# Local attention layers: unrolled loops, the token shift done on chip by TensorE and evictions, rotary halves joined on VectorE

**Profile.** How to read it: one execution, slowest core, us unless ns; L and a number is a source line. 1 busy time by engine, 2 the same in 40 slices (tenths; PEclk the granted TensorE clock), 3 DMA queues, 4 the chain that set the end, 5 groups by cost and what they waited for, 6 DMA issues and landing times. The chain is left out here.

```text
span 4470.0 us, 63793 instructions
## 1 busy us (share of the span) xinstructions
PE 3399.2 (76%) x20672; PEld 2455.3 (55%) x20672; DVE 2306.8 (52%) x6203; ACT 1518.3 (34%) x3734; POOL 252.7 (6%) x356
## 2 busy tenths in 40 slices
PE   5699999746865995899599388548353928899879
PEld 4577777644863793344378268537332924444434
DVE  1466666315633753576475266433462445556455
ACT  2333333424532552255255145312111212245412
POOL 1100000010000000000000000021202020001100
PEclk8899999878987998799799789878676959989789
DMA  5100000050000000000100000016301714400034
GB/s 159 41 2 4 2 4 0 11 179 7 5 9 22 1 7 6 14 1 1 30 3 7 23 4 6 8 61 200 103 3 64 204 36 93 97 1 1 4 81 110
DMA packets 122499, 180.44 MB, mean 40 GB/s; under 512 B 47304, under 2 KB 93128, under 8 KB 117704
## 3 DMA queue, kind: packets, MB, share of 16 engines
q1 hardware_dynamic: 113832, 160.70, 12.9%
q0 software_dynamic: 7424, 16.86, 1.2%
q10 hardware_dynamic: 1056, 0.52, 0.0%
HBM read 148.86 MB, written 20.53 MB: 38 GB/s over the span
## 5 line engine op out<-in xcount | busy, mean ns | idle before, releaser
L162 PE MATMUL ps<-ident,xn 128*128 128x128 f32 x272 | 68.2, 428 | 472.1 <-DVE xn L143 280.9
L1143 PE MATMUL ps<-arena 32*128 32x512 f32 (+3 forms) x1024 | 328.6, 595 | 10.0 <-DVE arena L1326 5.0
L1157 PE MATMUL ps<-arena 32*128 32x512 f32 (+3 forms) x1024 | 328.3, 581 | 9.8 <-ACT arena L1275 9.6
L162 PEld LDWEIGHTS ps<-ident,xn 128*128 128x128 f32 x272 | 50.1, 219 | 487.4 <-DVE xn L143 295.4
L759 PEld LDWEIGHTS ps<-arena 128*128 128x128 f32 x2048 | 262.3, 192 | 97.1 <-issue 95.9
L1275 ACT ACTIVATE arena<-ps 128x512 f32<-128x512 f32 (+3 forms) x384 | 199.1, 549 | 273.5 <-DVE ps L1362 139.2
L2537 ACT ACTIVATE arena<-arena 128x192 f32<-128x192 f32 x512 | 226.5, 444 | 171.1 <-DVE arena L2673 171.1
L851 ACT ACTIVATE arena<-ps,arena 128x512 f32<-128x512 f32 x256 | 176.0, 688 | 315.1 <-DVE arena L927 313.8
L2356 PEld LDWEIGHTS ps<-ident,arena 128*128 128x128 f32 x2048 | 237.4, 192 | 56.6 <-DVEq L2636 45.4
L2356 PE MATMUL ps<-ident,arena 128*128 128x128 f32 x2048 | 240.6, 276 | 28.1 <-DVEq L2636 23.0
L733 PE MATMUL ps<-arena 128*128 (+1 forms) x512 | 259.6, 594 | 0.0
(11 more groups left out here) (301 smaller groups left out, 6744.2 us busy)
## 6 DMA issues: line engine op xcount, KB each, us to landing
arena<-in_l_w SPq DMA_DIRECT2D x80, 512.0 KB, 4.5
arena<-gates_dram SPq DMA_DIRECT2D x64, 512.0 KB, 6.5
arena<-in_l_w SPq DMA_DIRECT2D x48, 514.0 KB, 4.6
arena<-slots_in SPq DMA_DIRECT2D x32, 256.0 KB, 3.0
arena<-in_l_w SPq DMA_DIRECT2D x34, 192.0 KB, 2.4
slots_out<-arena SPq DMA_DIRECT2D x20, 260.0 KB, 5.5
arena<-arena SPq DMA_DIRECT2D x68, 64.0 KB, 2.2
slots_in<-arena POOLq DMA_DIRECT2D x16, 256.0 KB, 9.4
```

The source lines that it names most:

```text
L1143: pe.matmul(k.ps[:, MAX_BANKS[mm % len(MAX_BANKS)], 0:cols], b["q"][group(j), g, bt * SEQ + t * P:bt * SEQ + (t + 1) * P], b["k"][group(j) ...
L1157: o = pe.matmul(k.ps[:, bank, first:SEQ], b["k"][group(j), g, bt * SEQ + t * P:bt * SEQ + (t + 1) * P], b["q2"][group(j), it % 2, first:SE ...
```

**Old kernel.**

- time, median of 3: 4480.43 us
- profiled execution: its own time: 4471.79 us
- its span: 4470.0 us
- mean granted clock of TensorE: 0.867 of full speed
- busy: PE, DVE, ACT, POOL: 3399.2, 2306.8, 1518.3, 252.7 us
- first call, first layer: last norm before the shift (L143) from: 1002.8 us
- projection (L2342) from: 1042.4 us
- projection stage, starts of the last rotation product (L2635): 1120.75, 1126.90, 1133.04 us
- end of the lengths (L2506) to the next L2635: 1123.78 to 1126.90 us
- attention (L2379) from: 1151.5 us
- copy of the low halves for the second shift (L2727) at: 1308.6 us
- second norm (L130) from: 1340.5 us
- end of the layer (memset L2754): 1392.7 us
- PE busy in 1037 to 1151, clock: 103.14 of 114 us, 0.98
- PE busy in 1151 to 1288, clock: 127.43 of 137 us, 0.96

**Computes.**

```python
# inside reference(): one of four pairs of blocks; x is (4, 512, 128), float32
x = x + 0.5 * _L1_ffn_ref(_layernorm(x), ...)      # first call of the local layers
x = x + _L1_attn_ref(_layernorm(x), ...)
x = x + 0.5 * _L1_ffn_ref(_layernorm(x), ...)      # second call, same weights

# _L1_ffn_ref: DEPTH = 2 of these layers, HEADS = 8, DIM_HEAD = 64, WINDOW = 64, QK_SCALE = 8
def shift_token(t):
    t1, t2 = jnp.split(t, 2, axis=-1)
    t2 = jnp.pad(t2, ((0, 0), (1, 0), (0, 0)))[:, :-1]
    return jnp.concatenate([t1, t2], axis=-1)
def _layer(x, wqkv, qs, ksc, wo, lg, lb, w1, b1, w2, b2):
    h = shift_token(x)
    q, k, v = jnp.split(h @ wqkv, 3, axis=-1)      # 8 heads of 64 each
    q, k = l2norm(q) * qs, l2norm(k) * ksc
    q, k = rotary_xpos(q, k)       # q * cos * scale + rotate_half(q) * sin * scale; k with 1 / scale
    o = local_attention(q, k, v)   # each query sees itself and the 64 keys before it; softmax
    x = x + o @ wo
    h = shift_token(x)
    h = (h - mu) / jnp.sqrt(var + 1e-05) * lg + lb
    a, g = jnp.split(h @ w1 + b1, 2, axis=-1)
    return x + (a * gelu(g)) @ w2 + b2
```

**Modification.**

- The loops of the local layers are written out over all 16 tiles and 32 half tiles, and the FFN over its 12 steps.
- First shift: TensorE transposes y itself; ScalarE evicts features 0 to 63 of each group to xT, VectorE features 64 to 127 one column further, and clears the first column of each sequence. The projection reads xT; the staging copy into hs is gone.
- Second shift: two products per two sequences with shift matrices (a new input, move), evicted by ScalarE; GpSimd copies the low halves. The transfers of both shifts are gone.
- Rotary: VectorE makes the sine part (swp), GpSimd the cosine part (qr), VectorE adds both one tile later (join), and TensorE transposes the sum, 8 blocks a tile.
- Attention: no masked queries; each score product takes the 64 rows of its head, and even and odd heads go to different banks. The factor of the masked queries is in the cosine and sine tables. GpSimd copies half of the early values, which VectorE did.

```diff
-        pe.wait_ge(k.sem("lf_halves_joined"), 2 * ll + 1)
-        pe.wait_ge(k.sem("lf_shifted"), SHIFTS * (2 * ll + 1))
-        transpose_pe(k, pe, k.xn)
-        pe.wait_ge(k.sem("xT_ready"), (k.xt_calls[m] + 2 * layer + 1) * GROUPS)
+        tile = ll * TILES
...
+        for g in range(GROUPS):
+            if layer:
+                pe.wait_ge(k.sem("lf_ffn_added"), ll * GROUPS)
+            else:
+                pe.wait_ge(k.sem("ln_done"), ln * GROUPS + g + 1)
+            for j in range(TPG):
+                o = pe.transpose(k.ps[:, TURN_HOME[g], j * P:(j + 1) * P], b["y"][:, g * TPG + j, :], k.ident[:, :])
+            o.then_inc(k.sem("ln_transposed"), 1)
         pe.wait_ge(k.sem("lf_weights"), 32 * (ll + 1))
 
...
-                o = pe.matmul(k.ps[:, 3 * (t % 2) + part, :], b["hs"][:, t % TPG, :], b["wqkv"][:, part, :],
+                o = pe.matmul(k.ps[:, 3 * (t % 2) + part, :], k.xT[:, t * P:(t + 1) * P], b["wqkv"][:, part, :],
...
-                pe.wait_ge(k.sem("lf_rotated"), tile + (t + 1 + LEAD))
-                pe.wait_ge(k.sem("lf_keys"), tile + (t + LEAD))
-                for c in range(2 * PAIRS):
-
-                    for part in ("qr", "swp"):
-                        o = pe.matmul(k.ps[:, 6 + c // PAIRS, c % PAIRS * P:(c % PAIRS + 1) * P],
-                                      b[part][:, t % 2, c * P:(c + 1) * P], k.ident[:, :],
-                                      start=(part == "qr"), stop=(part == "swp"))
...
+        def turn(t):
+            pe.wait_ge(k.sem("lf_rotated"), tile + t + 1)
+            if t:
+                pe.wait_ge(k.sem("lf_keys"), tile + t)
+            for c in range(2 * PAIRS):
+                o = pe.transpose(k.ps[:, 6 + c // PAIRS, c % PAIRS * P:(c % PAIRS + 1) * P],
+                                 b["qr"][:, t % 2, c * P:(c + 1) * P], k.ident[:, :])
+            o.then_inc(k.sem("lf_turned"), 1)
 
         for t in range(3):
...
+            def score(pair, parity, to, key, keys):
+                return pe.matmul(k.ps[:, 2 * half + parity, pair * SEEN + to:pair * SEEN + to + keys],
+                                 b["qT"][rows[parity], 2 * half + pair, t * P:(t + 1) * P],
+                                 b["kT"][rows[parity], 2 * half + pair, t * P + key:t * P + key + keys], start=True, stop=True)
+
+            for pair in range(2):
+                score(pair, 0, 0, P, P)
+                o = score(pair, 1, 0, P - WINDOW, SEEN)
+                score(pair, 0, P, P - WINDOW, WINDOW).then_inc(k.sem("lf_scores"), 1)
+            o.then_inc(k.sem("lf_scores"), 1)
...
+        for u in range(2 * TILES):
+            turn_probs(u)
+            if u + 2 < 2 * TILES:
+                scores(u + 2)
+            if u % 2 == 0 and u:
+                turn_out(u // 2 - 1)
+            values(u)
+            if u % 2 == 0 and u:
+                project_out(u // 2 - 1)
+        turn_out(TILES - 1)
+        project_out(TILES - 1)
+
+        y = b["y"].rearrange("p (s t) d -> p s t d", t=TPG)
+        pe.wait_ge(k.sem("lf_tables"), 64 * (n + 1))
+        pe.wait_ge(k.sem("lf_added"), tile + TILES)
+        for i in range(2):
+            own = k.ps[:, i, :].rearrange("p (s t d) -> p s t d", s=2, t=TPG)
+            pe.matmul(k.ps[:, i, :], b["move"][:, 0, :], b["y"][:, 2 * i * TPG:2 * (i + 1) * TPG, HALF:DIM], start=True, stop=False)
+            pe.matmul(own[:, :, 1:TPG, :], b["move"][:, 1, :], y[:, 2 * i:2 * i + 2, 0:TPG - 1, HALF:DIM], start=False, stop=True)\
+                .then_inc(k.sem("lf_shifted"), 1)
 
         transpose_pe(k, pe, k.xn, ln + 1 + layer)
...
+        for step in range(GROUPS * CH):
+            up(step)
+            if step % CH == 1 and step > CH:
+                down(step // CH - 1)
+        down(GROUPS - 1)
...
+        for g in range(GROUPS):
+            a.wait_ge(k.sem("ln_transposed"), calls * GROUPS + g + 1)
+            a.activation(k.xT[0:HALF, g * GROUP:(g + 1) * GROUP], k.ps[0:HALF, TURN_HOME[g], :], ACT.Copy)\
+                .then_inc(k.sem("xT_ready"), 1)
...
+        keep(0)
+        keep(1)
+        lengths(0)
+        for t in range(TILES):
+            if t + 2 < TILES:
+                keep(t + 2)
+            if t + 1 < TILES:
+                lengths(t + 1)
+            a.wait_ge(k.sem("lf_turned"), tile + t + 1)
+            for half, (dst, first) in enumerate((("qT", 0), ("kT", P))):
+                o = a.activation(b[dst][:, :, t * P + first:t * P + first + P],
+                                 k.ps[:, 6 + half, :].rearrange("p (a b) -> p a b", a=PAIRS), ACT.Copy)
+            o.then_inc(k.sem("lf_keys"), 1)
...
+        for i in range(2):
+            a.wait_ge(k.sem("lf_shifted"), 2 * ll + i + 1)
+            a.activation(k.xn[:, 2 * i * TPG:2 * (i + 1) * TPG, HALF:DIM], k.ps[:, i, :].rearrange("p (t d) -> p t d", d=HALF),
+                         ACT.Copy).then_inc(k.sem("lf_moved"), 1)
...
+def local_pool(k, po, m, n, ln):
+    b = local_layout(k)
+    for layer in range(LAYERS):
+        ll = n * LAYERS + layer
+        tile = ll * TILES
+        for t in range(TILES):
+            qk, turned = (x.rearrange("p (a h d) -> p a h d", a=2, d=HDL) for x in (b["qk"][:, t % TPG, :], b["qr"][:, t % 2, :]))
+            po.wait_ge(k.sem("lf_scaled"), tile + t + 1)
+            if t >= 2:
+                po.wait_ge(k.sem("lf_turned"), tile + t - 1)
+            po.tensor_tensor(turned, qk, b["tc"][:, t % TPG, :, :].unsqueeze(2).broadcast_to([P, 2, HEADSL, HDL]), ALU.mult)\
+                .then_inc(k.sem("lf_cosines"), 1)
+        for t in range(TILES):
+            if t >= 2:
+                po.wait_ge(k.sem("lf_values"), 2 * (tile + t - 1))
+            po.wait_ge(k.sem("lf_kept"), tile + t)
+            src = b["v"][WINDOW:P, t, :].rearrange("p (a h d) -> p a h d", h=2, d=HDL)[:, :, 1, :]
+            po.drain()
+            po.tensor_copy(b["early"][WINDOW:P, t % 2, :, HDL:P], src).then_inc(k.sem("lf_early"), 1)
+            if t >= 2:
+                po.drain()
+                po.wait_ge(k.sem("lf_added"), tile + t - 1)
+                po.tensor_copy(k.xn[:, t - 2, 0:HALF], b["y"][:, t - 2, 0:HALF])
+        po.wait_ge(k.sem("lf_added"), tile + TILES)
+        po.drain()
+        po.tensor_copy(k.xn[:, TILES - 2:TILES, 0:HALF], b["y"][:, TILES - 2:TILES, 0:HALF])
+        po.drain()
+        po.sem_inc(k.sem("lf_low"), 1)
 
...
+        v.drain()
+        for g in range(GROUPS):
+            v.wait_ge(k.sem("ln_transposed"), calls * GROUPS + g + 1)
+            v.tensor_copy(k.xT[HALF:DIM, g * GROUP + 1:(g + 1) * GROUP], k.ps[HALF:DIM, TURN_HOME[g], 0:GROUP - 1])\
+                .then_inc(k.sem("lf_high"), 1)
...
-            v.tensor_tensor(qk, qk, bc(norms, HDL), ALU.mult)
+            qk = b["qk"][:, t % TPG, :].rearrange("p (h d) -> p h d", d=HDL)
+            v.tensor_tensor(qk, qk, bc(norms, HDL), ALU.mult).then_inc(k.sem("lf_scaled"), 1)
             v.drain()
-            qk, turned, swapped = (x.rearrange("p (a h d) -> p a h d", a=2, d=HDL)
-                                   for x in (b["qk"][:, t, :], b["qr"][:, t % 2, :], b["swp"][:, t % 2, :]))
-            v.wait_ge(k.sem("lf_turned"), tile + (t - 1 + LEAD))
+            qk, swapped = (x.rearrange("p (a h d) -> p a h d", a=2, d=HDL) for x in (b["qk"][:, t % TPG, :], b["swp"][:, t % 2, :]))
+            if t >= 2:
+                v.wait_ge(k.sem("lf_turned"), tile + t - 1)
             for half in range(2):
                 own, other = (slice(half * 32, half * 32 + 32), slice((1 - half) * 32, (1 - half) * 32 + 32))
                 v.tensor_tensor(swapped[:, :, :, own], qk[:, :, :, other],
-                                b["ts"][:, t, :, own].unsqueeze(2).broadcast_to([P, 2, HEADSL, 32]), ALU.mult)
-            v.tensor_tensor(turned, qk, b["tc"][:, t, :, :].unsqueeze(2).broadcast_to([P, 2, HEADSL, HDL]), ALU.mult)
+                                b["ts"][:, t % TPG, :, own].unsqueeze(2).broadcast_to([P, 2, HEADSL, 32]), ALU.mult)
             v.drain()
-            v.sem_inc(k.sem("lf_rotated"), 1)
...
+        def join(t):
+            v.wait_ge(k.sem("lf_cosines"), tile + t + 1)
+            both = b["qr"][:, t % 2, :]
+            v.tensor_tensor(both, both, b["swp"][:, t % 2, :], ALU.add).then_inc(k.sem("lf_rotated"), 1)
+
+        add_squares(0)
+        for t in range(TILES):
+            if t + 1 < TILES:
+                add_squares(t + 1)
+            rotate(t)
+            if t:
+                join(t - 1)
+        join(TILES - 1)
+        v.wait_ge(k.sem("lf_keys"), tile + TILES)
+
...
+    down, carry = _np.eye(P, k=1, dtype=f), _np.zeros((P, P), f)
+    carry[P - 1, 0] = 1.0
+    a["lf_move"] = c(_np.stack([down, carry], axis=1))
...
```

More of the change, by code:

```diff
@@ L2245, in local_layout @@
     b["mask"] = a.take(2, 2, SEEN)
-    b["half"] = a.take(2)
+    b["move"] = a.take(2, P)
     b["cos"], b["sin"] = a.take(TPG, 2, HDL), a.take(TPG, 2, HDL)
@@ L2296, in local_sync @@
```

(221 more changed lines are left out.)

255 lines of the change are left out of this document (69 added, 186 removed).

**Effect.** Change in run time: +0.37%.

The changed kernel takes 4493.04 us, the median of 13 runs (4484.24 to 4502.22), against 4475.6 us for the kernel before in 13 runs (4464.82 to 4490.02): the ratio is 1.0037, with a 95% interval of 1.0023 to 1.0051. It is slower by about 17 us. That small difference is the rest of two large ones.

The account below looks back on a forecast made before the run. It took a one-tile wait chain of about 9.3 us to bound the projection stage, and PE to be busy through most of attention. 220 - 215 - 120 - 25 = -140 us, about 4340 us; range 4245 to 4460.

Parts of the forecast that it names:

- the 220 it was given: Projection stage: +200 us for the lost overlap over 64 tiles, plus 20 for GpSimd's products and a colder PE.
- The lost overlap: Projection stage: the late join makes one tile the whole round, about 9.3 us instead of 6.15, +200 us.
- The failed step: Projection stage: GpSimd's products beside VectorE and a colder PE together add 20 us.
- The prediction's own five terms: Projection round: keys 0.97, squares to lengths 2.5, VectorE norms, scaling and swapping 3.1, join 1.25, PE and handovers 1.4 us.
- its strongest way to the other side: Projection stage: PE half as fast, GpSimd blocks VectorE, +375 us; attention gains only 40; about 4575 us; slower 0.11.
- The shifts: Both token shifts: TensorE replaces the transfers, costing about 5 us; 8 times 27 us saved, -215 us.
- Attention: Attention stage: shorter scores in the 4.1 us round, no sequence-end drain; about 127 us a layer, -120 us.
- The FFN: FFN: "the same" as in attention, -25 us.

**Why the prediction was wrong.**

It forecast 4340 us and a gain of 140; the kernel became 17 us slower. The main cause is the projection stage, which grew by 357 us over four layers and so took back the 339 us that the other stages gave. It grew because the join of tile t on VectorE (the sum of cosine and sine part) stands behind the rotation of tile t+1, so that the wait chain through VectorE, PE and ScalarE covers one tile where it could cover two. With only that join put right behind its own rotation a tile took 7.71 us instead of 12.27, and the kernel 4248.64 us, 0.9469 of the kernel before, where the changed kernel stands at 1.0037.

Against the forecast, stage by stage: the projection cost 137 us more than the 220 it was given, attention gave 46 us less than 120, the shifts gave 34 us more than 215, the FFN and its norm 9 us less than 25.

**The lost overlap: right mechanism.** The prediction said that the late join turns a loop of two tiles at 6.15 us each into a loop of one tile, at 9.3 us, and put +200 us on it. Its terms come near the trace: keys 1.09 us with their handover (0.97 forecast), squares to lengths 2.43 (2.5), VectorE from the lengths to the join 3.28 when GpSimd's part is taken off (3.1), join 1.24 (1.25). With the early join the loop spans two tiles and VectorE's own work becomes the limit: it was busy 76.41 of 80 us.

**The failed step: the price of what runs beside the loop.** The prediction gave GpSimd's product beside VectorE and the colder PE together 20 us, and took 220 us for the stage; it cost 357 us. Two terms of the loop were mis-sized:

- GpSimd's product takes 2.34 us and begins with VectorE's swaps, which then take 3.48 us for two instead of 1.29, 2.19 us more a tile. With the product on VectorE instead, the swaps were back at 1.29 us. 2.19 us for 64 tiles is 140 us. The Trainium skill ("SBUF — State Buffer", "Who interferes with whom") says that a VectorE instruction with two SBUF inputs contends with a GpSimd instruction that reads SBUF, and that the ports they share are an exclusive lock. The trace agrees: in 63 of 64 tiles the first swap took 2.88 us and ended 0.55 us behind the product, and the second took 0.68 us, as if alone.
- The transposes took 1.97 us, not the 1.2 assumed. PE idles 5.7 to 7.4 us in front of them (except at a layer's first tile and its last three), and the granted clock was 0.50 while they ran, where it was 1.00 in the steady part of this stage before. With PE kept busy by added products the clock was 1.00, the transposes took 1.09 us and a tile 11.39 us. 0.88 us for 64 tiles is at most 56 us; that kernel's stage was 41 us shorter. The Trainium skill ("TensorE: Matmul & The Clock Gate", Part 1) says that the reduced clock is the default and activity releases it; the runs agree.

The prediction's own five terms add up to 9.22 us, and 9.22 + 2.19 + 0.88 is 12.29 us; measured were 12.27. Had every tile cost 6.12 us more, that would be 392 us; it came to 357, since the stage before took 12 us a layer beyond its 16 rounds and the changed one 3 us.

The prediction did name this case, "a round of 12 us", as its strongest way to the other side, and priced it at +375 us. It was treated as a risk when it was what the change's own structure brings about: the scaling releases GpSimd's product and the swaps at the same moment, in every tile, and a loop with three engines in turn leaves PE idle in every tile.

Without the late join the stage would still have grown: by 98 us with the early join, and by 35 us with the cosine product on VectorE as well, since VectorE then makes a sum (1.23 us a tile) that PE made before. That kernel took 4180.60 us, 0.9331 of the kernel before, and all of that gain comes from the other stages.

**The shifts: right.** It gave the removed transfers 215 us. They brought 143.4 for the first shifts and 106.0 for the second, 249 us. The second ones came as forecast: 32 us before, 4.8 to 6.4 us after. The first ones gave more than 27 us a layer (33.6 to 38.1), because the transposes, evictions and staging copies behind the transfers went out of the way too: in a call's first layer the transposes now run beside the norm and the projection begins 3.3 us behind it, in its second layer 5.8 to 6.0 us behind the last FFN sum.

**Attention: right sign, too large.** It gave 120 us for shorter scores and for the drain at the ends of the sequences, with 127 us a layer after the change; 74.4 us came, and a layer took 137.7 us. Before, a tile took 8.4 to 8.6 us and the tile at a sequence's end 11.0 to 12.8; after, nearly all take 7.85 and none more than 8.0. So the drain was worth about 11 us a layer and the steady round 0.63 us a tile. Both gains are real; the 127 us leave nothing for what stands around the rounds. 127 us is 3.97 us for each of 32 half tiles. The half tile came to 3.93 us, even a little less, but filling the pipeline and its end cost another 11.9 us a layer, where they cost some 9.4 before. The steady round became only 0.32 us a half tile shorter though its scores fell from 1.71 to 1.10 us. How much of that is due to the 64-row products, to their banks or to their order wasn't tried.

**The FFN** gave 9.4 us and the norm 6.3, for 25 forecast. Why it was less isn't shown.

**What to carry to other kernels.**

When a step is moved later in one engine's program, follow the chain through all engines that it releases and count over how many tiles it closes; here one tile's delay made a chain of 12.27 us the period of every tile, where the same chain over two tiles gave 7.71 us. Price that chain with what will really run at the same moment: work handed to GpSimd that starts together with a VectorE instruction on two SBUF operands cost VectorE about its whole length (2.19 of 2.34 us), and a loop that left TensorE idle for 5.7 us or more a round had its next products at half clock. A bad case that the dependencies bring about in each round is the forecast, not the risk.

**What the runs showed of the hardware.**

- VectorE's product of two SBUF operands and GpSimd's, started within 0.02 us of each other: in 63 of 64 tiles GpSimd's took 2.34 us and VectorE's first instruction 2.88 instead of 0.68 us. In one tile VectorE's first went ahead in 0.69 us; then GpSimd's product took 2.90 us and VectorE's second instruction 2.83. One waits for the other, and the pair of VectorE's instructions took 3.44 to 3.48 us either way:

```profile
1022.96 2.90 POOL L2571 TENSOR_TENSOR arena<-arena 128x1024 f32<-128x1024 f32 x1 [29.38 <-DVE arena L2632]
1022.97 3.44 DVE L2639 TENSOR_TENSOR arena<-arena 128x512 f32<-128x512 f32 x2
```

- The same multiplication costs VectorE 1.22 us, so handing it over saved VectorE 1.22 and cost it 2.19.
- TensorE's clock in a short round. In the changed kernel, behind 5.7 to 7.4 us of idle time, the transposes took 1.97 us in every round, at a granted clock of 0.50. Behind 0.85 us, with TensorE busy 74 of 80 us, they took 1.09 us at 1.00. Between these the idle time just before them didn't decide it: with the join early, the same 4.04 us of idle time stood before transposes of 1.09 us in one tile and of 1.97 us in another. So a forecast for such a round needs both prices.

```profile
1090.11 1.09 PE L2338 MATMUL ps<-ident,arena 128*128 128x128 f32 x8 [4.04 <-DVE arena L2646]
...
1113.60 1.97 PE L2338 MATMUL ps<-ident,arena 128*128 128x128 f32 x8 [4.04 <-DVE arena L2646]
```

- Idle time of TensorE off the critical path cost time on it: 0.88 us of the 12.27 us round, which products that nobody needs gave back.
